# Beginnings of four stages: order of norms and weights, one queue for the output weights, clears in parts

### Which function is being tuned?

```python
x = x + _L0_xattn_ref(_layernorm(x), ctx, ctx, W_Q, W_K, W_V, W_O, b_Q, b_K, b_V, b_O)
x = x + _L0_ffn_ref(_layernorm(x), rhs)              # int8 rounding of both sides, one product
x = x + _L1_xattn_ref(_layernorm(x), ctx, ctx, mask, w_q, w_k, w_v, w_o)   # 16 heads of 16
x = x + _L1_ffn_ref(_layernorm(x), g1, g2, wq, wk, wv, wo, gate, w1, w2, w3)
# the last: rmsnorm, causal self-attention with rotary positions and 4 key heads,
# rmsnorm, four experts of which each row takes two
```

### Which lines change?

In the rotary stage the norms of batch 0 stand ahead of the wait for the weights. In the projections the eight loads of w_o are issued by GpSimd with a semaphore of their own, and TensorE turns the other four weights first. In both attentions only group 0 of QS (vector engine) and of KS (GpSimd) is cleared before the start, GpSimd clears the other groups of both afterwards, and TensorE waits for them by group; the six key loads of the first group are issued by ScalarE.

```diff
+    def clear_rows(self, eng, tile, g, value, signal, done=None):
+        per = tile.shape[1] // GROUPS
+        for e in range(2):
+            eng.memset(tile[e * HALF:e * HALF + DH1, per * g:per * (g + 1), :].bitcast(F32), value).then_inc(signal, 1)
+            if done is not None:
+                eng.wait_ge(signal, done + e + 1)
+
     def set_queries(self, dve):
-        for e in range(2):
-            dve.memset(self.QS[e * HALF:e * HALF + DH1, :, :].bitcast(F32), 0.0).then_inc(self.queries_set, 1)
+        self.clear_rows(dve, self.QS, 0, 0.0, self.queries_set)
 
     def set_keys(self, pool):
-        for e in range(2):
-            pool.memset(self.KS[e * HALF:e * HALF + DH1, :, :].bitcast(F32), 1.0).then_inc(self.keys_set, 1)
-            pool.wait_ge(self.keys_set, e + 1)
+        self.clear_rows(pool, self.KS, 0, 1.0, self.keys_set, 0)
         pool.memset(self.maxes[:, :, :].bitcast(F32), 0.0).then_inc(self.keys_set, 1)
         pool.wait_ge(self.keys_set, 3)
+        for g in range(1, GROUPS):
+            self.clear_rows(pool, self.KS, g, 1.0, self.keys_set, self.set_before(g - 1))
+            self.clear_rows(pool, self.QS, g, 0.0, self.keys_set, self.set_before(g - 1) + 2)
+
+    def set_before(self, g):
+        return 3 + 4 * g
...
+                if i == 0:
+                    pe.wait_ge(self.keys_set, self.set_before(p // 2))
...
-            for c in range(DC):
-                for g in range(GROUPS):
-                    sp.dma_start(slots[:, g % 2, :, :], w_o[...]).then_inc(wts_ld, 16)
...
             load_mask(0)
+            for c in range(DC):
+                for g in range(GROUPS):
+                    pool.dma_start(slots[:, g % 2, :, :], w_o[...]).then_inc(wo_ld, 16)
             norm.root(pool, 0, passed, minus_half)
...
-            pe.wait_ge(wts_ld, 16 * (4 + DC * GROUPS))
+            pe.wait_ge(wts_ld, 16 * 4)
...
             mm.then_inc(turned0, 1)
+            pe.wait_ge(wo_ld, 16 * DC * GROUPS)
...
-                    heads.load_group(sp, i, g)
+                    heads.load_group(sp, i, g, ("q",) if i == 0 and g == 0 else ("q", "k"))
...
         def _(act):
+            heads.load_group(act, 0, 0, ("k",))
             act.preload_act_table_set("natural_log_exp_and_others")
...
         def _(dve):
+            norm_a.statistics(dve, 0, passed, lambda t: rows_of(X, 0, t))
+            first_norm(0, 0)
+            second_norm(0, 0)
             dve.wait_ge(wts_ld, 16 * N_LD)
             for w, turned, n in ((wq, wq_turned, H1), (wk, wk_turned, KV)):
...
-            norm_a.statistics(dve, 0, passed, lambda t: rows_of(X, 0, t))
-            first_norm(0, 0)
-            second_norm(0, 0)
```

More of the change, by code:

```diff
@@ L938, in group_taken_in, with load_group @@
         return g if n % 2 == parity and 0 <= g < NG else None
+    def clear_rows(self, eng, tile, g, value, signal, done=None):
[4 more added lines that the diff above has]
+                eng.wait_ge(signal, done + e + 1)
     def set_queries(self, dve):
-        for e in range(2):
-            dve.memset(self.QS[e * HALF:e * HALF + DH1, :, :].bitcast(F32), 0.0).then_inc(self.queries_set, 1)
+        self.clear_rows(dve, self.QS, 0, 0.0, self.queries_set)
     def set_keys(self, pool):
-        for e in range(2):
-            pool.memset(self.KS[e * HALF:e * HALF + DH1, :, :].bitcast(F32), 1.0).then_inc(self.keys_set, 1)
-            pool.wait_ge(self.keys_set, e + 1)
+        self.clear_rows(pool, self.KS, 0, 1.0, self.keys_set, 0)
         pool.memset(self.maxes[:, :, :].bitcast(F32), 0.0).then_inc(self.keys_set, 1)
         pool.wait_ge(self.keys_set, 3)
-    def load_group(self, sp, i, g):
+        for g in range(1, GROUPS):
[3 more added lines that the diff above has]
+        return 3 + 4 * g
+    def load_group(self, sp, i, g, kinds=("q", "k")):
         if i:
@@ L958, in load_group @@
                 (self.QS, "q", 2, (0, 0, 1)), (self.KS, "k", 2 if self.kv_slots == PAIRS else 1, (0, 1, 0))):
+            if what not in kinds:
+                continue
             for e in range(2):
@@ L1309, in phase_ffn_l1_projections @@
         q_hi, q_lo = sb("q_hi", [P, DC, S], F32R), sb("q_lo", [P, DC, S], F32R)
-        built, wts_ld, steps_ps, turned0, setup_sem = (
-            sem(n) for n in ("built", "wts_ld", "steps_ps", "turned0", "setup"))
+        built, wts_ld, wo_ld, steps_ps, turned0, setup_sem = (
+            sem(n) for n in ("built", "wts_ld", "wo_ld", "steps_ps", "turned0", "setup"))
         passed, dve_steps = sem("passed"), sem("dve_steps")
@@ L1424, in _ @@
             load_mask(0)
+            for c in range(DC):
+                for g in range(GROUPS):
+                    slots = raw_o[:, c, g // 2 * P:(g // 2 + 1) * P].rearrange("p (j e d) -> p e j d", e=2, d=DH1)
+                    pool.dma_start(slots[:, g % 2, :, :],
+                                   w_o[c * P:(c + 1) * P, g * GROUP * DH1:(g + 1) * GROUP * DH1].rearrange(
+                                       "p (j d) -> p j d", d=DH1)).then_inc(wo_ld, 16)
             norm.root(pool, 0, passed, minus_half)
@@ L1926, in _ @@
         def _(dve):
[L1927 to L1933, removed]
             sem.start(dve, k_ready, q_ready, lo_ready)
@@ L1950, in _ @@
             second_norm(0, 0)
+            dve.wait_ge(wts_ld, 16 * N_LD)
+            for w, turned, n in ((wq, wq_turned, H1), (wk, wk_turned, KV)):
+                src = w[:, :, :].rearrange("p c (h e d) -> p (c h) e d", h=n, e=2)
+                dst = turned[:, :, :].rearrange("p c (h e d) -> p (c h) e d", h=n, e=2)
+                dve.tensor_scalar(dst[:, :, 0, :], src[:, :, 1, :], -1.0, None, ALU.mult)
+                ins = dve.tensor_copy(dst[:, :, 1, :], src[:, :, 0, :])
+            ins.then_inc(wts_ready, 1)
             def body(i, has_next):
```

### Where does the old version spend its time?

One profiled execution on the slowest core, in us unless ns is written; L12 is line 12 of the kernel. 1 busy time (PEld: TensorE's weight loads), 2 busy tenths in 40 slices (PEclk: granted clock), 3 DMA queues, 4 the chain that ended last, 5 costly groups with the idle time before them and its releaser, 6 DMA issues. The chain is left out here.

```text
span 2642.8 us, 45987 instructions
## 1 busy us (share of the span) xinstructions
PE 2300.2 (87%) x15521; PEld 1560.4 (59%) x15589; DVE 1887.9 (71%) x3594; ACT 1499.1 (57%) x2725; POOL 918.6 (35%) x1003
## 2 busy tenths in 40 slices
PE   2899999999996785999999588799997589999998
PEld 1677777777774553333333244455554478888886
DVE  7877887787774885888888377677774556666664
ACT  2777777676772342777777211466664444545443
POOL 3555455555542112011111111123334134445453
PEclk8999999999998987899999698899998689999999
DMA  7444444443442774333332023322220444445442
GB/s 177 104 87 99 94 91 100 93 101 84 90 96 55 244 250 165 111 116 98 98 98 71 22 75 95 98 72 68 75 67 26 127 134 151 147 142 151 143 147 49
DMA packets 219415, 284.94 MB, mean 108 GB/s; under 512 B 53535, under 2 KB 131616, under 8 KB 219200
## 3 DMA queue, kind: packets, MB, share of 16 engines
q1 hardware_dynamic: 203520, 248.30, 34.4%
q0 software_dynamic: 15680, 33.88, 5.2%
HBM read 156.15 MB, written 64.55 MB: 84 GB/s over the span
## 5 line engine op out<-in xcount | busy, mean ns | idle before, releaser
L386 POOL TENSOR_SCALAR l_row_probs<-l_row_probs,l_sums_inv 128x384 f32<-128x384 f32 (+2 forms) x384 | 364.9, 965 | 391.5 <-DVE l_sums_inv L509 391.5
L1130 DVE TENSOR_REDUCE l_maxes<-l_ps 128x2 fp32r<-128x1024 f32 x256 | 311.4, 1222 | 65.2 <-PE l_ps L1008 61.8
L1183 ACT ACTIVATE l_probs<-l_ps 128x1024 f32<-128x1024 f32 x256 | 258.1, 1022 | 91.8 <-PE l_ps L1047 91.4
L604 ACT ACTIVATE l_row_probs<-l_ps,l_minus_max 128x512 f32<-128x512 f32 (+3 forms) x512 | 263.4, 538 | 11.7 <-DVE l_minus_max L492 11.5
L1130 DVE TENSOR_REDUCE sa_maxes<-sa_ps 128x2 fp32r<-128x1024 f32 (+3 forms) x256 | 204.0, 821 | 80.3 <-PE sa_ps L1016 80.2
L492 DVE TENSOR_REDUCE l_minus_max<-l_ps 128x1 f32<-128x512 f32 (+3 forms) x512 | 218.3, 485 | 48.3 <-PE l_ps L742 48.3
L1183 ACT ACTIVATE sa_probs<-sa_ps 128x1024 f32<-128x1024 f32 (+1 forms) x192 | 165.8, 879 | 82.5 <-PE sa_ps L1056 82.5
L738 PE MATMUL l_ps<-l_K,l_Q 128*128 128x256 f32 (+2 forms) x512 | 205.6, 402 | 0.3 <-ACT l_row_probs L604 0.3
L756 PE MATMUL l_ps<-ident,l_row_probs 128*128 128x128 f32 x1280 | 165.3, 276 | 7.4 <-POOL l_row_probs L386 3.9
L740 PE MATMUL l_ps<-l_K,l_Q_hi 128*128 128x256 f32 (+2 forms) x512 | 167.5, 327 | 0.0
L629 ACT ACTIVATE l_probs<-l_ps 128x1024 f32<-128x1024 f32 x128 | 132.6, 1036 | 57.1 <-PE l_ps L756 57.1
(11 more groups left out here) (367 smaller groups left out, 5735.5 us busy)
## 6 DMA issues: line engine op xcount, KB each, us to landing
ex_raw<-in_L_ffn_w_dram SPq DMA_DIRECT2D x171, 256.0 KB, 3.6
l_K<-l_K_hi SPq DMA_DIRECT2D x256, 128.0 KB, 2.3
l_Q<-l_Q_hi SPq DMA_DIRECT2D x128, 128.0 KB, 2.3
l_Q<-l_Q_lo SPq DMA_DIRECT2D x128, 128.0 KB, 2.3
l_QS<-l_q SPq DMA_DIRECT2D x192, 64.0 KB, 2.2
l_KS<-l_k SPq DMA_DIRECT2D x192, 64.0 KB, 2.2
sa_QS<-sa_q SPq DMA_DIRECT2D x192, 64.0 KB, 2.2
l_v<-kv_V SPq DMA_DIRECT2D x8, 1024.0 KB, 6.6
```

What stands on the lines that cost most here:

```text
L386: pool.tensor_scalar(part, part, sums_inv[:, n % 2, qt:qt + 1], None, ALU.mult).then_inc(scaled, 1)
L604: act.activation(row_probs[:, n % 2, to:to + w], ps[:, at:at + w], ACT.Exp, bias=minus_max[:, n % 2, qt:qt + 1], accum_out=sums[:, n % 2, ...
L1130: dve.tensor_reduce(self.maxes[:, n % 3, slot:slot + HALF + 1:HALF], ps[:, to:to + 2 * BANK].rearrange("p (e m) -> p e m", e=2)[:, :, off: ...
L1183: act.activation(self.probs[:, n % 4, :, to:to + w], ps[:, at:at + 2 * BANK].rearrange("p (e m) -> p e m", e=2)[:, :, 0:w], ACT.Exp, scale ...
```

### How fast was the old version?

| what | before |
|---|---|
| median of three runs (lowest, highest) | 2642.3 us (2639.18, 2643.52) |
| the profiled execution: time, span | 2644.62 us, 2642.8 us |
| PE, DVE, ACT, POOL busy | 87%, 71%, 57%, 35% |
| projections: first load issued, first PE work | 828.33, 840.49 us |
| first attention: first load issued, first PE work | 1039.02, 1048.95 us |
| rotary stage: first load issued, first PE work | 1492.63, 1511.81 us |
| second attention: first load issued, first PE work | 1660.19, 1669.02 us |

### Did it help?

About level: a run takes 0.48% less time than it did.

With the whole change the kernel takes 2631.2 us (median of 6 runs, 2624.02 to 2634.69) against 2642.69 us beside it (6 runs, 2639.18 to 2645.29). The ratio is 0.9952 with a 95% interval of 0.9939 to 0.9965; that is 9.2 to 16.1 us less, 12.7 in the middle, 11.5 between the medians. It is faster by more than 0.2%.

The account below looks back on a forecast made before the run. The prediction took TensorE's waits at four stage beginnings to bound the kernel, each gain shortening the whole equally: 7.7 + 3.5 + 3.4 + 3.5 = 18.1 us less, so 2624 us, range 2616 to 2633.

Parts of the forecast that it names:

- the rotary stage: Beginning of the rotary stage: norms fill the vector engine's 8.53 us wait, only the turning stays behind them; 7.7 us less.
- the landing of loads: Stage beginnings: rhs lands 6.0 us after issue in the projections; the second attention's loads land near 1665.6.
- First changed attention: Beginning of the first changed attention: key loads issued from ScalarE go beside the query loads; 3.4 us less.
- Second attention: Beginning of the second attention: quarter-size clears save 5.2 us, but then the loads decide; 3.5 us less.
- Projections: Beginning of the projections: TensorE no longer waits for the output weights, which land hidden; 3.5 us less.
- the premise that a beginning shorter by some time makes the run shorter by as much: All four stages: a pipeline over eight batches starts when TensorE does, so the whole gain at a beginning reaches the end.
- four terms: Gains at the four stage beginnings: rotary 7.7, projections 3.5, first attention 3.4, second attention 3.5 us.
- My way to a slower kernel: Projections: 512 short pieces cost GpSimd 5 us per output weight load, start 27 us late, kernel takes 2655 us; slower 0.03.

### Why was the prediction right in its direction and its range, and its gain too large by some 5 us?

I forecast 18.1 us less, 2624 us, with a range of 2616 to 2633 us. The kernel takes 2631.2 us, inside the range; the change is worth 12.7 us (interval 9.2 to 16.1) and not 18.1.

The main cause of the gain is the rotary stage. The vector engine had waited 8.5 us for tables that its norms don't need. With the norms moved ahead, and nothing else changed, TensorE's first work came 12.03 us behind the stage's first load instead of 18.6 to 19.2 us, and the kernel took 2635.24 us against 2643.89 us, 9.8 us less (6.6 to 13.2). I forecast 7.7 us for this step; the beginning became 6.5 to 7.2 us shorter, and the stage 7.6 us shorter in the mean of the profiles. The reasoning held, down to the turning of 0.7 us that stays behind the norms.

Two steps failed. The first is the landing of loads, sized from single rows of the old kernel, where one queue issues one load after another. It entered the sum three times:

- First changed attention, 3.4 us forecast for issuing the keys beside the queries. The time from the stage's first load to TensorE's first work went from 8.98 to 9.93 us in different profiles only to 8.00 to 8.50 us, 1.2 us less in the mean.
- Second attention, 3.5 us forecast for smaller clears of the constant rows and for the keys' second queue. The clears do stop gating: each that the start needs took 0.91 us and the last ended 2.4 us behind the first load. Then I let the loads land 5.4 us behind it; they let TensorE go at 7.5 us, 1.3 us sooner than in the old kernel and not 3.5 (my own figures for that landing, 1665.6 against 1669.02, give 3.4). With the key loads issued by SyncE again, behind the queries, it was 7.58 instead of 7.51 us: issuing ended 2.8 us later and landing was quicker, 1.8 instead of 3.5 us per load of keys. So the second queue as arranged was worth nothing there. Part of the reason is that the loads behind the twelve also started sooner: when they were held back until the twelve had landed, TensorE started at 6.47 us. The Trainium skill states in "DMA: Bandwidth & Descriptors", section "Issuing engines are not separate DMA queues", that loads started by different engines run on the same 16 DMA engines, and that starting them from several saves only the sequencer's time. The trace agrees so far: the issuing got shorter, and the start moved by 0.07 us.
- Projections, 3.5 us forecast, from the weight rhs landing 6.0 us after its issue. TensorE did wait for rhs and no longer for the output weights, which were hidden as forecast, and there sooner (12.8 us behind the first load in the profile of the whole change, where I had 15.7); GpSimd issued all eight in 5.95 us, 0.74 us each. But rhs landed after 5.5 and 5.6 us in two profiles of the changed beginning and after 8.2, 8.3 and 8.6 us in three others. TensorE began 8.15 and 8.32 us behind the first load in the first kind, 11.22 to 11.57 us in the second, against 12.16 to 12.85 us before: 4 us less or 1 us less. With the output weights' move alone the kernel took 2640.21 us, 3.4 us less (1.1 to 5.8).

The second is the premise that a beginning shorter by some time makes the run shorter by as much. It held within the noise of the profiles in three stages. It failed in the second attention: of 1.3 us gained at the start 1.0 us was left 355 us later, but 0.2 us at the attention's last output products (0.2 to 0.5 us over four profiles). Four output products on the way took 1.10 us in the old stage and 1.89 us in the changed one, at a granted clock of 1.00 and of 0.54, with the same 1.8 us of idle time before them. They took 1.10 us in all three profiles of the old stage and 1.34 to 1.89 us in all five of the changed one; why the clock falls earlier there isn't shown.

In the means of the profiles, kernels without the part in question against those with it (for the attention stages without the two kernels whose loads were arranged otherwise), the four beginnings are 6.9, 2.5, 1.2 and 1.35 us shorter: 18.95 to 12.03, 12.60 to 10.11, 9.43 to 8.25 and 8.83 to 7.48. The stages are 7.6, 3.4, 0.9 and 0.2 us shorter: 166.70 to 159.14, 210.38 to 206.95, 453.24 to 452.38 and 982.48 to 982.32, the last with the experts behind it. That is 12.0 us together, within the measured 9.2 to 16.1. The three parts run alone (the norms, the output weights, both attentions) give 9.8, 3.4 and 2.1 us, 15.3 together, each to within 2.3 to 3.3 us, so nothing shows that they help or hinder each other. That the measured time lies inside the range owes something to the range's width: one of its four terms came out at its size.

The two profiled executions differ by 20.4 us, which looks like my 18.1 and isn't: 3.5 us of it lie in the first stage, which is the same code in both, at a granted clock of 0.99 instead of 0.98, and the profiled execution of the new kernel was the fastest of six.

What stays open: why rhs lands after 5.5 us in some executions and after 8.2 to 8.6 in others. Holding back the load of ctx until the weights had landed left it at 8.2 us, so it isn't ctx. The mask and the output weights on GpSimd's queue are in flight in both kinds, and I didn't separate them. In the early kind rhs was issued 0.35 to 0.40 us ahead of the first output weight, in the late kind at most 0.10 us ahead; that goes with the difference and isn't shown to cause it.

My way to a slower kernel, eight costly issues on GpSimd, would have needed 5 us each; they took 0.74.

### What carries over to other kernels?

At a stage's beginning, look for an engine that waits for data that its next work doesn't need: moving that work ahead of the wait is the surest gain, since it adds no transfer. When instead loads are taken off one queue or issued from a second one, count the bytes in flight and not the issues: the landing times read from a serial queue no longer hold, and the loads behind them start sooner too. Follow a gain at the beginning to the last instruction of its stage, since a point on the way can still show what the end has lost. And check a stage that the change doesn't touch before you believe a difference between two single profiles.

### What did the runs show of the hardware that I had not expected?

- Six loads of 32 KB landed in 1.8 to 1.9 us each from one queue and in 3.3 to 3.8 us when twelve were issued from two queues at once; with the next loads right behind, TensorE could start at the same time in both ways, 7.4 to 7.6 us behind the first issue, and with these held back at 6.5 us.
- The same load of 256 KB, issued 2.6 to 3.0 us behind the stage's first, landed after 5.5 to 5.6 or after 8.2 to 8.6 us in different executions of nearly the same program.
- TensorE's clock stayed at 1.2 GHz for nearly all of the first 29 us of an attention stage in one profile (mean 0.52 of full speed) and rose to 2.4 GHz within them in another (0.70), after nearly the same idle time; ScalarE's copy for the fourth pair of the stage came 3.2 us earlier with a start only 0.4 us earlier.
- Near the end of the second attention, four products took 1.10 us at a granted clock of 1.00 in the old stage and 1.89 us at 0.54 in the changed one, after the same 1.8 us of idle time: 0.8 us of a gain of 1.0 us went there.
- A load of 512 pieces of 64 bytes cost GpSimd 0.74 us to issue, no more than a load of the mask (0.86 us).
